# Windowed-attention layers: value transfers issued behind the scores, normalised rows evicted ahead of the exponentials, one sine product per operand

**Profile.** How to read it: one execution, slowest core, us unless ns; L and a number is a source line. 1 busy time by engine, 2 the same in 40 slices (tenths; PEclk the granted TensorE clock), 3 DMA queues, 4 the chain that set the end, 5 groups by cost and what they waited for, 6 DMA issues and landing times.

```text
span 3717.5 us, 161213 instructions
## 1 busy us (share of the span) xinstructions
PE 3560.3 (96%) x70252; PEld 2615.3 (70%) x70252; DVE 3183.7 (86%) x4806; ACT 2839.8 (76%) x5234; POOL 2505.3 (67%) x2051
## 2 busy tenths in 40 slices
PE   6999999869999999999999999999999999999997
PEld 2222222357888888888888888888888888888885
DVE  7999999568888888888888888888888888888884
ACT  3999999757777777777777777777777777777773
POOL 3212111268778787787878787877778787778883
PEclk8999999889999999999999999999999999999999
DMA  4110000034444444444444444444444444444442
GB/s 120 40 41 23 23 21 17 18 104 110 117 115 116 116 118 112 115 117 114 125 110 113 116 120 124 110 112 114 117 123 118 110 112 116 134 119 110 114 109 61
DMA packets 210251, 366.49 MB, mean 99 GB/s; under 512 B 37106, under 2 KB 81734, under 8 KB 209222
## 3 DMA queue, kind: packets, MB, share of 16 engines
q1 hardware_dynamic: 209482, 355.05, 35.9%
HBM read 236.73 MB, written 111.67 MB: 94 GB/s over the span
## 4 chain that ended last, share of the span: by engine, by line
PE 73%; POOL 2%; issue 2%; DVE 1%; ACT 1%; DMA 0%; POOLq 0%; SPq 0%; ACTq 0%; DVEq 0%
PE PA L1341 14%; PE PB L1417 10%; PE PD L1369 9%; PE PD L1430 9%; PE PB L1341 7%; PE PC L1391 7%; PE PA L1400 4%; PE PC L1464 3%; PE PC L1455 3%; PE PC L1448 3%; PE PC L1385 2%; PE PD L1333 1%; POOL T L1269 1%; PE PC L1439 1%; POOL Ew L1245 1%
## 5 line engine op out<-in xcount | busy, mean ns | idle before, releaser
L1251 POOL TENSOR_TENSOR T<-T 128x1024 f32<-128x1024 f32 x384 | 907.8, 2375 | 29.9 <-DVE T L1709 29.5
L1269 POOL TENSOR_TENSOR T<-T,rn 128x1024 f32<-128x1024 f32 x384 | 731.0, 1904 | 27.7 <-POOL rn L1262 1.3
L1341 PE MATMUL PA<-Wqkv,XS 128*128 128x512 f32 x2304 | 633.4, 410 | 10.3 <-DVE XS L1664 9.2
L759 DVE TENSOR_REDUCE negmax<-p_max 128x1 f32<-128x1024 f32 x512 | 588.9, 1215 | 15.6 <-PE p_max L659 13.5
L821 ACT ACTIVATE E<-p_low 128x512 f32<-128x512 f32 x1024 | 554.0, 596 | 27.8 <-PE p_low L683 17.1
L1341 PEld LDWEIGHTS PA<-Wqkv,XS 128*128 128x128 f32 x2304 | 418.0, 195 | 81.0 <-DVE XS L1664 11.1
L1717 DVE TENSOR_REDUCE ss<-SQ 128x32 f32<-128x2048 f32 x192 | 436.9, 2275 | 0.0
L1682 DVE TENSOR_REDUCE sm<-Ew 128x16 f32<-128x1024 f32 x192 | 233.6, 1217 | 220.4 <-ACT Ew L1554 220.4
L1369 PE MATMUL PD<-ident,T 128*128 128x128 f32 x3072 | 409.4, 276 | 7.3 <-POOL T L1269 5.9
L1430 PEld LDWEIGHTS PD<-Wo,OT 128*128 128x128 f32 x3072 | 365.5, 192 | 61.5 <-issue 61.3
L1417 PEld LDWEIGHTS PB<-ET,VW 64*64 64x64 f32 x24576 | 377.9, 135 | 44.0 <-issue 23.4
(11 more groups left out here) (161 smaller groups left out, 6890.9 us busy)
## 6 DMA issues: line engine op xcount, KB each, us to landing
VW<-v_rows SPq DMA_DIRECT2D x768, 256.0 KB, 4.5
v_rows<-Vs SPq DMA_DIRECT2D x192, 512.0 KB, 6.1
Wraw<-in_Wqkv SPq DMA_DIRECT2D x40, 192.0 KB, 5.8
QA<-parts_q SPq DMA_DIRECT2D x384, 16.0 KB
KA<-parts_k SPq DMA_DIRECT2D x192, 32.0 KB
fs<-XC SPq DMA_DIRECT2D x48, 127.0 KB
parts_q<-AO SPq DMA_DIRECT2D x8, 384.0 KB, 2.7
parts_k<-AO SPq DMA_DIRECT2D x8, 384.0 KB, 3.3
```

Source lines behind the costliest of these rows:

```text
L759: dve.tensor_reduce(negmax[:, qh, c, qt:qt + 1], p_max[:, k % 2, :], axis=AX.X, op=ALU.max, negate=True).then_inc(s_mr.sem, 1)
L1251: pool.tensor_tensor(out=t_, in0=t_, in1=T2[:, i * HALF:(i + 1) * HALF], op=ALU.add).then_inc(ad.sem, 1)
L1269: pool.tensor_tensor(out=t_, in0=t_, in1=rn[:, p, i * LH:(i + 1) * LH].unsqueeze(2).broadcast_to([P, LH, LD]), op=ALU.mult).then_inc(no.se ...
L1341: mm = pe.matmul(pair[:, half, :], XS[:, b, i, 1:P + 1], Wqkv[:, l % 2, j, lo:lo + 512], start=(k == 0), stop=(k == 2))
```

**Timings so far.**

| what | value |
|---|---|
| median of 3 runs | 3729.74 us (3721.35 to 3730.43) |
| the profiled execution's own time | 3719.33 us |
| its span | 3717.5 us |
| busy share of the span: TensorE, VectorE, ScalarE, GpSimd | 96%, 86%, 76%, 67% |
| TensorE busy from 1500 to 2500 us, granted clock there | 988.84 of 1000.00 us, 1.00 |
| write of the values (512 KB), from issue to landing | 6.1 us |
| load of the values (four of 256 KB each as listed), from issue to landing | 4.5 us |
| instruction queue (q8), packets and MB | 627, 10.27 |

**Task.**

```python
for i in range(DEPTH):                                   # 6
    x = attn_layer(shift_tokens(x), Wqkv[i], q_scale[i], k_scale[i], Wo[i]) + x
    x = ffn_layer(shift_tokens(x), ln_g[i], ln_b[i], W1[i], b1[i], W2[i], b2[i]) + x

def attn_layer(x, Wqkv, qs, ksc, Wo):
    q, k, v = heads of x @ Wqkv
    q = l2norm(q) * qs
    k = l2norm(k) * ksc
    q = q * cos * scale + rotate_half(q) * sin * scale   # rotate_half: concat(-x2, x1)
    k = k * cos * inv + rotate_half(k) * sin * inv
    return local_attention(q, k, v) @ Wo                 # softmax in windows, then the values

def ffn_layer(x, g, bln, W1, b1, W2, b2):
    xn = layernorm(x) * g + bln
    a, gate = split(xn @ W1 + b1)
    return a * gelu(gate) @ W2 + b2
```

**Change tried.** SyncE now waits in slot s for the scores of tile s-2, then issues the write of tile s-1 and behind it the loads of tile s-2. ScalarE does the eviction of the normalised rows of the feed-forward (d = 0) before the exponentials of that slot, not after them. On VectorE the two sine products of an operand, each of a half of every head, become one instruction over both halves, which reads the halves in swapped order.

```diff
@@ on_sp, in the loop over slots
+            if is_tile(s - 2):
+                sp.wait_ge(sc.sem, sc.at(s - 2))
             if is_tile(s - 1):
-                values_in(s - 1)
-            if is_tile(s):
-                values_out(s)
+                values_out(s - 1)
+            if is_tile(s - 2):
+                values_in(s - 2)
@@ on_act, in the loop over slots
+            if d == 0 and is_step(u - 2):
+                ff_norm(u - 2)
             if is_tile(s - 2):
                 exponentials(s - 2)
-            if d == 0 and is_step(u - 2):
-                ff_norm(u - 2)
@@ on_dve, rotate(n, i)
-            for j in range(2):
-                e = dve.tensor_tensor(out=dst[:, :, j * hf:(j + 1) * hf], in0=src[:, :, (1 - j) * hf:(2 - j) * hf],
-                                      in1=tab[:, u % 2, 1, i, j * hf:(j + 1) * hf].unsqueeze(1)
-                                      .broadcast_to([P, LH, hf]), op=ALU.mult)
-            e.then_inc(t2.sem, 1)
+            swapped = src.rearrange("p h (j e) -> p h j e", j=2)[:, :, ::-1, :]
+            sines = tab[:, u % 2, 1, i, :].rearrange("p (j e) -> p j e", j=2).unsqueeze(1).broadcast_to([P, LH, 2, hf])
+            dve.tensor_tensor(out=dst.rearrange("p h (j e) -> p h j e", j=2), in0=swapped, in1=sines, op=ALU.mult)\
+                .then_inc(t2.sem, 1)
```

**Estimate beforehand.** TensorE was taken to bound the kernel, with only idle time to win: 3729.7 us, less 27 for the gap in the scores, plus 4 for transfers under the attention, gives about 3707 us, between 3690 and 3752 us.

**After the run.** The kernel needs nearly the same time, 0.31% less.

The kernel after took 3711.07 us (median of 11 runs, 3704.77 to 3720.86), the kernel before 3724.64 us (median of 11). The ratio, here that of the means of the runs (3712.9 and 3724.5 us), is 0.9969, with a 95% interval of 0.9957 to 0.9981: 0.31%, or about 11.5 us. Executions of either kernel differ by up to 16 us among themselves, so one profiled execution alone says little about a change of this size.

The account below looks back on a forecast made before the run.

Parts of the forecast that it names:

- What bounds the layers: In the layers, TensorE bounds the kernel, busy 988.84 of 1000 us; only its idle time can be won.
- The 27 us at the scores: Scores of slot d=1: a TensorE gap of 0.57 us in each of 48 steps goes, 27 us gained.
- Who holds the instructions up: Scores of slot d=1: TensorE's instructions arrive behind the 512 KB write of the values, which takes 6.1 us to land.
- The 4 us taken off: Attention, now with transfers under it: its 128 small products need instructions and little slack is left; 4 us lost.
- VectorE was off the path: Merged sine product on VectorE: 0.15 us saved an operand, 56 us over 192 tiles, but nothing in the sum.
- The landing of the write: Write of the values: must land before the next copy of values, some 6 to 7 us behind the scores.
- The strongest way to the other side: Attention's instruction fetch: 0.57 us stall in each of 192 slots, 109 us, time about 3812 us; slower by over 0.3%: 0.21.

**Why the prediction was right in its time and wrong in its reasons.**

**What bounds the layers.** That TensorE is the bound and only its idle time can be won held. It was 98.9% busy between 1500 and 2500 us before, 99.4% after (994.37 of 1000.00 us).

**The 27 us at the scores.** A step is four slots, one for each tile (d = 0 to 3). The forecast was that a gap of 0.57 us in the scores of slot d=1, once in each of 48 steps, comes of late instructions and goes. It went: 18.2 us in 2000 us became 0.8. The Trainium skill, "Runtime: NRT & Kernel Launch", section "Instruction fetch mechanics", says that the sequencer refills its instruction memory by a DMA queue of its own, in blocks of 16 KiB or 256 instructions, and that the cost of a border between blocks is mostly hidden. The trace agrees with the blocks (627 packets with 10.27 MB, 16.4 KB each); hidden they are not here, where a block starts only as the loads of the values end.

**Who holds the instructions up.** This step failed. The prediction put it down to the 512 KB write of the values, because the gap followed 5.5 us behind the write's issue. With the write moved away alone the gap stayed (16.4 us in 2000); with the write issued twice it did not grow (15.9 us); with the loads alone moved away it was gone; and with half of the loads left out it was gone as well, and the kernel 27.5 us (0.74%) faster. It is the loads of the value windows. The write is issued behind them in the same queue: when the late packet of instructions starts, 507 of the 512 packets of the loads have started and only 12 of the 128 of the write (medians of 38 steps of the kernel before). A second write only adds bytes behind that packet. The Trainium skill, "DMA: Bandwidth & Descriptors", section "Queues, rings and completion order", says that each DMA engine takes turns between its queues and works off a whole packet of one before it goes to the next, typically of 9 to 17 descriptors. In the trace the packet of instructions started 2.3 us later with all of the loads than with half (12.23 against 9.95 us behind the slot's first mask product). No run shows when it was asked for, so whether the request came late or its turn did stays open.

**The 4 us taken off.** This term was mis-sized. The loads, moved behind the scores, meet the packet that the Wo product of the next slot d=1 needs: there, between the mask products of slots d=0 and d=1 (they stand right in front of the scores), the time lost against an undisturbed slot rose from 5.3 to 29.4 us in 46 steps, 24 us in place of 4. A second trace of the same kernel has 32.8. The loads' move by itself ended at a ratio of 1.0008 (1.0000 to 1.0017): of 29.3 us saved at the scores it gives back 15.4 at the Wo product and 12.6 between slots d=3 and d=0, where the write, left in its old place, meets another packet. This is where the expected gain went.

**What brought the measured 0.31%.** Two parts that the prediction gave nothing or the wrong reason, while the loads' move brought nothing. The write's move alone is worth 0.18% (ratio 0.9982, 0.9973 to 0.9991), the largest part. Why it brings this is not shown. Its trace has 5.1 us less of delays (sums over 46 steps, 52.5 to 47.4 us), 3.1 of them at the scores, but two traces of one kernel differ by 6.7 us in this sum. One small piece is seen in the traces: the stalls of the attention for late instructions, in one or two slots of a layer where the next layer's weights are loaded, were 1.6 us in 2000 before, 5.9 with the write doubled, and none in the six traces in which the write or the loads had moved. The merged sine product, together with the earlier eviction, is worth 0.10% (0.9990, 0.9981 to 0.9998). That VectorE was off the path was wrong by up to this much: the saving of 0.145 us an operand was rightly sized, and the attention in many slots starts when the very product ends that became shorter, since it needs its PSUM pair. One slot of a step, from the masks of d=2 to those of d=3, became 0.05 us shorter, some 2.4 us over 46 steps; the rest, and the eviction's share, are not shown.

**The landing of the write.** The fear that the later write holds back the next copy of the values was unfounded. Issued ahead of the loads, it lands in 3.4 us in place of 6.1, and ScalarE shows no wait for a landing from 1500 to 3500 us.

**The strongest way to the other side** named the right mechanism, a packet for later instructions caught by the moved transfers, but charged it to each of 192 slots. It struck at the Wo product of slot d=1, once in a step.

**The time.** 3707 us was forecast, a gain of 23 us; 3711.07 us was measured, against 3724.64 us, with a gain of 11.5 by the ratio. So half of the forecast gain came. The time lies in the range of 3690 to 3752 us, and 4 us from the forecast, by luck: the forecast started from a median of three runs that was 5 us above that of eleven, and the loads' move, which did take the gap away, was worth nothing by itself, and the gain came from the write's move for another reason than the forecast's and from the engines' parts, at which the sum had nothing.

**What to carry to other kernels.**

When TensorE stands idle for nothing that the profile shows, look for the packets of the instruction queue, and for which transfers fill the DMA engines just before. Look at the sizes of their packets too: here they told the loads from the write, and showed that the loads, not the write that had been issued last, were in front of the late packet. Moving the loads in time only moved the loss to other packets (ratio 1.0008); half of the loads took it away (0.74% faster). And before an engine is called off the path, look at which PSUM banks TensorE takes over from it: with a bank that comes free 0.15 us earlier, and an eviction moved, this kernel, 99% bound by TensorE, became 0.1% faster.

**What was not expected of the hardware.**

In these runs it mattered what stood in front of a packet of instructions, not how much was in flight. Another 512 KB written to DRAM in each slot, behind the loads, changed the time of one run by 0.07% (3724.13 us beside 3721.54), while leaving out two loads of the same sum in each slot made the kernel 0.74% faster: the packet started as the loads ended, at 12.23 us with all and at 9.95 with half. With a write in front, and the loads moved away, a packet started at 13.15 us in place of 11.49, so nothing here says that writes weigh less than loads. A write of 512 KB lands in 3.4 us when it is issued ahead of the loads, and in 6.1 us behind them. A multiply that reads PSUM with the two halves of every head in swapped order runs as fast as one in plain order (1213 against 1215 ns).
